# Four convolution blocks on one core: hats on ScalarE, an x load moved, kept residual sums, no memsets behind image 0's gathers

## The chip, the cores and the metric

The kernel runs on one core of a Trainium2 chip. The metric is the device time of one execution in microseconds (us). Runs of the kernel before: 623.04, 625.24 and 625.51, median 625.24. A profile is taken of one more execution.

## The reference

x has 4 images of 512 channels and 32 x 32 pixels (the 4 images are the kernel's N, 1024 pixels its HW, a half 512 pixels). Four blocks follow each other:

- L0, a deformable block: a 1x1 convolution to 128 channels with scale, bias and Relu; a 3x3 convolution gives 18 offsets per pixel; for each of 9 taps the 128 channels are sampled bilinearly at the displaced position, and a 3x3 convolution is applied to the samples; Relu; a 1x1 convolution back to 512; plus x, Relu.
- L1, local self-correlation: for each pixel the products with its 5x5 neighbours, summed over 512 channels, normalised; a 1x1 convolution over the 512 channels and the 25 correlations; Relu.
- L2 and L3, bottlenecks: 1x1 to 128, 3x3, 1x1 to 512, each scaled; plus the block's input; Relu.

The bilinear weight of a corner is a product of two hats: the hat of row y0 is max(0, min(1 - f, 1 + f)) = max(0, 1 - |f|) with f the distance of the position from y0, the one of y0 + 1 is max(0, 1 - |1 - f|); the columns likewise. A position outside the image gets a zero weight by that.

## The kernel before

**Order.** All work is a list of items, `ORDER`, such as `gather.0.3.1` or `ex.3.2.0.1` (kind, image, then layer, half, chunk or tap). The list is written out, some 1520 items. Each engine walks it and issues its own kinds, so an engine's items stand in the list's order, and an item that waits holds up what is behind it on its engine. Waits are on semaphores. `BANK` gives 5 PSUM banks and `SLOT` the 4 slots of an SBUF ring to items in the order of the list; an item waits until the former user of its bank or slot is done (for a stored tile: until its store has landed).

**L0.** For each image, `conv1` (L636 on TensorE) makes the 128 channels per half, `taps` and `shift` the offsets, `index` (VectorE, L1021 to L1034, 8 steps) the cells and the index list of the gathers, `positions` (VectorE, from L1041) the distance, the hats and the 4 weights per sample. `table` writes the pixels to DRAM (image 0 from ScalarE's queue, the others from SyncE's). Then come 18 units per image (2 halves x 9 taps). A unit has 4 tiles of 128 pixels; an item `gather` issues two of them. GpSimd issues each tile as an indirect DMA of 256 KB (L573, 128 rows of four corners) into one of 12 slots (three units), followed by a tick, a one-element addition (L578), and behind the last tile of a unit two memsets of 120 elements (L583, the pauses). ScalarE weighs the first corner (`weigh`, L869), VectorE adds the other three (`blend`, L1143, 12 operations per unit), TensorE transposes (`turn`, L700), ScalarE copies (`sampT`, L877), TensorE multiplies (`tap`, L711). After 9 taps `hid` (ScalarE, L883) and four `out0` (TensorE, L719) close a half.

**L1 to L3.** Values are held as a high and a low part (fp32r), and a product is three matmuls (L600 to L602). `xsum`, `xhigh`, `xlow` split L0's output. `gram`, `copies`, `win`, `root`, `norm`, `corrT` and `gsT` make the correlations, `mixA` and `mixB` the 1x1 convolution of L1. In L2 and L3, `red` is the 1x1 convolution to 128 channels (12 matmuls per half), `redval`, `redhigh` and `redlow` its Relu and split; `cvA` (18 matmuls) and `cvB` (9) the 3x3 convolution; `cvval` and `cvhigh` (ScalarE, L936, L941) and `cvlow` (VectorE, L1184) its Relu and split. `ex` is the 1x1 convolution to one 128-channel chunk of a half: two matmuls with the identity add the residual's high and low parts (L787), three more the product. In L2, `exval` and `exhigh` (ScalarE) and `exlow` (VectorE) follow. In L3, `final` adds the bias and applies the Relu, on ScalarE for half 0 and on VectorE for half 1 (L1196), and `store` (SyncE, L529) writes the tile out.

**Overlap.** Image i+1's L0 is interleaved with L1 to L3 of image i. Image 3's L1 to L3 have nothing beside them. SyncE's queue holds the x loads (1 MB per half, L488), the weights, the tables of images 1 to 3, the residual x and the stores. At the start it issues image 0's x, seven weights (the last two L2's and L3's `w3`, 256 KB each), waits for image 0's table, issues w2, w3 and the correlation weights, and then walks the list, in which `xload.1.1` is the first item.

## Time and profile before

| | us |
|---|---|
| median of 3 runs | 625.24 |
| profiled execution | 620.96 |
| its span | 619.2 |
| TensorE busy (matmuls) | 570.1 |
| VectorE busy | 440.6 |
| GpSimd busy | 398.0 |
| ScalarE busy | 325.3 |

Busy times are those of the profiled execution. Matmuls are pipelined and overlap in the records, so TensorE's busy time is longer than the work that it is fed. PE is TensorE, PEld its weight load, DVE VectorE, ACT ScalarE, POOL GpSimd, SP SyncE; a q behind the name is the engine's queue of DMA issues. A record is given as start, duration, engine, line, operation, output<-inputs. Where a row has an arrow at its end, the engine was idle before it for so long, and the arrow names what it waited for.

### The profile page before, as it was taken

To read this page: it belongs to the slowest core of one execution; us is meant where nothing else is said; L and a number is where in the kernel's file an instruction comes from. 1 tells how busy PE (TensorE), PEld (TensorE's weight loads), DVE (VectorE), ACT (ScalarE), POOL (GpSimd) and SP (SyncE) were. 2 spreads that over 40 slices of the span, in tenths; PEclk is the share of its full clock that TensorE was granted. 3 is DMA by queue.
4 is the path that set the end of the run, shared out by engine and by line. 5 is a ranking of instruction groups with operands and counts; after the bars stand their busy time and mean duration, and the time that the engine had idled before them with its cause. 6 is when DMAs were issued, how large, how long until landed. Compare 5 with 4: busy or idle time off the path is not lost.

```text
span 619.2 us, 8913 instructions
## 1 busy us (share of the span) xinstructions
PE 570.1 (92%) x2574; PEld 423.7 (68%) x2574; DVE 440.6 (71%) x1289; ACT 325.3 (53%) x702; POOL 398.0 (64%) x742
## 2 busy tenths in 40 slices
...
DMA packets 48034, 110.08 MB, mean 178 GB/s; under 512 B 7655, under 2 KB 15911, under 8 KB 47858
## 3 DMA queue, kind: packets, MB, share of 16 engines
...
q14 instruction: 27, 0.22, 0.1%
...
## 4 chain that ended last, share of the span: by engine, by line
PE 60%; POOL 15%; DMA 9%; DVE 8%; issue 4%; ACT 3%; POOLq 0%; DVEq 0%; ACTq 0%
PE bank L600 13%; PE bank L602 13%; PE bank L601 13%; POOL patch L573 11%; DMA patch<-patch_tables,idx_all 6%; PE bank L711 6%; DVE samp L1143 4%; PE bank L787 4%; POOL tick L578 3%; PE bank L719 3%; PE bank L700 3%; DMA patch<-patch_table,idx_all 3%; PE bank L636 2%; PE bank L757 1%; PE bank L623 1%
## 5 line engine op out<-in xcount | busy, mean ns | idle before, releaser
L1143 DVE SCALAR_TENSOR_TENSOR samp<-patch,wgt_all,samp 128x128 f32<-128x128 f32 x864 | 241.9, 347 | 37.3 <-ACT samp L869 34.4
L573 POOL DMA_INDIRECT patch<-patch_tables,idx_all x216 | 220.4, 1020 | 40.1 <-DVE samp L1143 10.5
L869 ACT ACTIVATE samp<-patch,wgt_all 128x128 f32<-128x128 f32 x288 | 103.3, 396 | 101.7 <-DMA patch<-patch_tables,idx_all 48.4
L573 POOL DMA_INDIRECT patch<-patch_table,idx_all x72 | 71.1, 988 | 30.5 <-DVE idx_all L1034 19.7
L578 POOL TENSOR_TENSOR tick<-tick 1x1 f32<-1x1 f32 x288 | 77.6, 270 | 5.0
L711 PE MATMUL bank<-sampT,w 128*128 128x512 f32 x144 | 70.9, 598 | 3.5 <-ACT sampT L877 3.5
L700 PEld LDWEIGHTS bank<-ident_r,samp 128*128 128x128 f32 x288 | 36.4, 146 | 30.4 <-DVE samp L1143 14.3
L600 PE MATMUL bank<-x_high,l1w_high 128*128 128x512 f32 x128 | 53.5, 418 | 3.2 <-issue 2.8
L877 ACT ACTIVATE sampT<-bank 128x512 f32<-128x512 f32 x72 | 41.5, 588 | 25.1 <-PE bank L700 20.9
L700 PE MATMUL bank<-ident_r,samp 128*128 128x128 f32 x288 | 43.8, 284 | 10.9 <-ACT sampT L877 7.4
L601 PE MATMUL bank<-x_low,l1w_high 128*128 128x512 f32 x128 | 51.0, 398 | 0.0
L602 PE MATMUL bank<-x_high,l1w_low 128*128 128x512 f32 x128 | 50.9, 397 | 0.0
L719 PE MATMUL bank<-hid,w 128*128 128x512 f32 x64 | 33.2, 636 | 9.1 <-ACT hid L883 4.8
L1184 DVE TENSOR_TENSOR h_low<-ring,h_high 128x512 fp32r<-128x512 f32 x16 | 11.1, 691 | 39.6 <-ACT h_high L941 39.5
L711 PEld LDWEIGHTS bank<-sampT,w 128*128 128x128 f32 x144 | 25.6, 192 | 18.0 <-issue 11.5
L600 PE MATMUL bank<-x_high 128*128 128x256 f32 x128 | 37.0, 289 | 0.0
L636 PE MATMUL bank<-xa,w 128*128 128x512 f32 x64 | 30.9, 631 | 6.2 <-DMA xa<-in_x 5.9
L602 PE MATMUL bank<-x_high,x_low 128*128 128x256 f32 x128 | 36.2, 283 | 0.0
L601 PE MATMUL bank<-x_low,x_high 128*128 128x256 f32 x128 | 36.2, 283 | 0.0
L901 ACT ACTIVATE corr<-bank 32x320 f32<-32x320 f32 x64 | 27.4, 427 | 10.5 <-PE bank L602 9.2
L787 PE MATMUL bank<-xs_high,ident_r 128*128 128x512 f32 x64 | 30.7, 479 | 0.6 <-DVE h_low L1184 0.5
L600 PEld LDWEIGHTS bank<-x_high,l1w_high 128*128 128x128 f32 x128 | 24.6, 192 | 9.4 <-issue 4.9
...
## 6 DMA issues: line engine op xcount, KB each, us to landing
x_whole<-in_x SPq DMA_DIRECT2D x32, 256.0 KB, 5.4
out_y<-ring SPq DMA_DIRECT2D x32, 256.0 KB, 2.7
...
patch_tables<-midT SPq DMA_DIRECT2D x11, 256.0 KB, 5.3
xa<-in_x SPq DMA_DIRECT2D x8, 256.0 KB, 6.2
patch<-patch_table,idx_all POOLq DMA_INDIRECT x72, 5.3
...
```

The lines of the kernel that those rows point to most:

```text
L573: pool.indirect_dma_start(patch[:, n % SLOTS].rearrange("p a c -> p (a c)"), None, patches_n if i else patches_0, bass.IndirectOffsetOnAxi ...
L578: pool.tensor_tensor(tick[:, 1:2], tick[:, 0:1], tick[:, 0:1], ALU.add).then_inc(ticked, 1)
L600: pe.matmul(ps, w[0], a[0], start=start, stop=False)
L601: pe.matmul(ps, w[0], a[1], start=False, stop=False)
L602: return pe.matmul(ps, w[1], a[0], start=False, stop=stop)
L636: last = pe.matmul(ps[:], w1[:, c, :], xa[:, c, h * HALF:(h + 1) * HALF], start=c == 0, stop=c == KC - 1)
L700: last = pe.transpose(bank[TURN_BANK + u % 2][:, t * P:(t + 1) * P], samp[:, n % SAMPS, t, :], ident)
L711: pe.matmul(bank[TAP_BANK][:], w2[:, k, :], sampT[:, (UNITS * i + u) % SAMPS, :], start=k == 0, stop=k == TAPS - 1).then_inc(tap_done, 1)
L719: pe.matmul(ps[:], w3[:, m * P:(m + 1) * P], hid[:], start=True, stop=True).then_inc(out0_done, 1)
L787: pe.matmul(ps[:], ident_r[:], xs[p][:, m, h * HALF:(h + 1) * HALF], start=p == 0, stop=False)
L869: act.activation(samp[:, n % SAMPS, t, :], patch[:, g % SLOTS, 0, :], ACT.Copy, scale=wgt_all[:, i, (HT * h + t) * TAPS + k, 0:1]).then_in ...
L1143: dve.scalar_tensor_tensor(o_, g_, w_, o_, ALU.mult, ALU.add).then_inc(blended, 1)
```

## The change

- Hats: `positions` on VectorE loses the five operations that make the hats. The distance `far` becomes the ninth step of `index`. A new item `hats` on ScalarE makes the hats with four operations (Abs twice, Relu twice). The first gather of an image waits for eight of the nine steps of `index`.
- Image 1's x, half 1: SyncE issues it ahead of w2, w3 and the correlation weights.
- Pauses: in image 0 no memsets stand behind a unit's last gather; the ticks stay. In images 1 to 3 nothing changes.
- Kept residual, image 3 alone: for L3's eight `ex` and for the four `ex` of L2's chunks 0 and 1, the two identity matmuls are left out. GpSimd adds the high and the low part of the residual (`keep`, 12 operations of 128x512) into a tile that lies where the low part lay, once `red` has read it. In L2 VectorE adds product, bias and kept sum (`exsum`), ScalarE makes the high part with a Relu, VectorE the low part. In L3 VectorE adds (`add`), ScalarE applies the Relu in place (`final`), and SyncE stores.
- Order: the whole list is new (1547 items).

```
 ORDER = """
...
+pixels.0.0 shift.0 pixels.0.1 table.0.0 table.0.1 scale.0 scale.1 index.0 gather.0.0.0 hats.0 turnw.0 positions.0
+turnw.1 split.1 gather.0.0.1 split.4 split.3 split.5 gather.0.1.0 weigh.0.0.0 splitlow.5 blend.0.0.0 gather.0.1.1
+weigh.0.0.1 w3turn conv1.1.1 blend.0.0.1 xload.1.0 gather.0.2.0 weigh.0.1.0 gather.0.2.1 turn.0.0 xload.2.1 w3scale
...
+redval.3.3.1 redhigh.3.3.1 keep.3.3.0.2 redlow.3.3.1 cvB.3.3.0 keep.3.3.0.0 keep.3.3.1.1 cvA.3.3.1 cvval.3.3.0
+keep.3.3.1.2 keep.3.3.0.1 cvhigh.3.3.0 cvlow.3.3.0 ex.3.3.0.0 ex.3.3.0.1 add.3.0.0 ex.3.3.0.2 add.3.0.1 final.3.0.0
+cvB.3.3.1 add.3.0.2 store.3.0.0 final.3.0.1 store.3.0.1 final.3.0.2 store.3.0.2 ex.3.3.0.3 cvval.3.3.1 cvhigh.3.3.1
+add.3.0.3 cvlow.3.3.1 final.3.0.3 ex.3.3.1.0 store.3.0.3 ex.3.3.1.3 add.3.1.0 ex.3.3.1.2 add.3.1.3 final.3.1.0
+ex.3.3.1.1 add.3.1.2 store.3.1.0 final.3.1.3 add.3.1.1 store.3.1.3 final.3.1.2 store.3.1.2 final.3.1.1 store.3.1.1
...
+def kept_sum(i, layer, m):
+
+    return i == KEPT and (layer == 3 or m < KEPT_TILES)
...
             sp.wait_ge(tabled[0], table_dmas(0))
+            sp.wait_ge(conv1_done, nth(("conv1", 0, 1)))
+            load_x(1, 1)
             for t, d in ((flat(w2), w2t), (w3[:], w3t)):
...
-                        pool.wait_ge(index_done, INDEX_STEPS * nth(("index", i)))
+                        pool.wait_ge(index_done, INDEX_STEPS * nth(("index", i)) - 1)
...
-                        for _ in range(PAUSES if t == HT - 1 else 0):
+                        for _ in range(PAUSES if i and t == HT - 1 else 0):
...
+                elif it[0] == "keep":
+                    _, i, layer, h, m = it
+                    cols = slice(h * HALF, (h + 1) * HALF)
+                    pool.wait_ge(red_done, nth(("red", i, layer, h)))
+                    pool.tensor_tensor(kept[:, m, cols], xs[0][:, m, cols].bitcast(fp32),
+                                       xs[1][:, m, cols].bitcast(fp32), ALU.add).then_inc(keep_done, 1)
...
-                    for p in range(2):
+                    alone = kept_sum(i, layer, m)
+                    for p in range(0 if alone else 2):
                         pe.matmul(ps[:], ident_r[:], xs[p][:, m, h * HALF:(h + 1) * HALF], start=p == 0, stop=False)
...
+                elif kind == "hats":
+                    i = it[1]
+                    act.wait_ge(index_done, INDEX_STEPS * nth(("index", i)))
+                    if i:
+                        act.wait_ge(a_step, (A_STEPS - INDEX_STEPS) * nth(("positions", i - 1)))
+                    first = 4 * (nth(it) - 1)
+                    act.activation(hat[:, 0], far[:], ACT.Abs).then_inc(hats_done, 1)
+                    act.activation(hat[:, 1], far[:], ACT.Abs, bias=1.0, scale=-1.0).then_inc(hats_done, 1)
+                    for d in range(2):
+                        act.wait_ge(hats_done, first + d + 1)
+                        act.activation(hat[:, d], hat[:, d], ACT.Relu, bias=1.0, scale=-1.0).then_inc(hats_done, 1)
...
+                elif kind == "final" and it[1] == KEPT:
+                    made = ("add", *it[1:])
+                    act.wait_ge(add_done, nth(made))
+                    act.activation(slot(made), slot(made), ACT.Relu).then_inc(last_done, 1)
...
-                link(dve.tensor_tensor(far[:], pos[:], cell[:], ALU.subtract))
-                link(dve.tensor_scalar(hat[:, 0], far[:], -1.0, 1.0, ALU.mult, ALU.add), False)
-                link(dve.tensor_scalar(hat[:, 1], far[:], -1.0, 2.0, ALU.mult, ALU.add))
-                link(dve.scalar_tensor_tensor(hat[:, 0], far[:], 1.0, hat[:, 0], ALU.add, ALU.min), False)
-                link(dve.tensor_tensor(hat[:, 1], far[:], hat[:, 1], ALU.min))
-                link(dve.tensor_scalar(hat[:], hat[:], 0.0, None, ALU.max))
+                dve.wait_ge(hats_done, 4 * nth(("hats", image)))
...
+                elif kind in ("exsum", "add"):
+                    _, i, h, m = it
+                    layer = 2 if kind == "exsum" else 3
+                    bias = bn[:, 3, 2 + m:3 + m] if layer == 2 else prm[:, L3_B3 + m:L3_B3 + m + 1]
+                    wait_slot(dve, it)
+                    dve.wait_ge(keep_done, nth(("keep", i, layer, h, m)))
+                    dve.wait_ge(ex_done, nth(("ex", i, layer, h, m)))
+                    dve.scalar_tensor_tensor(slot(it), at_bank(("ex", i, layer, h, m))[:], bias,
+                                             kept[:, m, h * HALF:(h + 1) * HALF], ALU.add,
+                                             ALU.add).then_inc(exsum_done if layer == 2 else add_done, 1)
```

Of the lists that the excerpt does not show: in ScalarE's, `hid.2.1` followed `weigh.3.4.0` and now follows `weigh.3.2.1`, while `hid.1.1` and `hid.3.0` stay behind `weigh.2.1.0` and `weigh.3.11.0`. In L2 of image 3, TensorE's old list has `cvA.3.2.1` behind `cvB.3.2.0`, the new one ahead of it; in L3 it is the other way round.

## Rows read from the trace of the kernel before

**Rows 1.** Stretches: length, PE, PEld, DVE, ACT, POOL busy (count), clock, DMA share, GB/s

```profile
24.35:56.71 32.36, 20.63 (x76) 12.71 (x77) 21.03 (x63) 13.98 (x29) 28.68 (x51) 0.76 0.99 352
56.71:134.52 77.81, 61.43 (x285) 43.68 (x284) 65.98 (x228) 38.40 (x91) 67.93 (x131) 0.88 0.81 254
134.52:478.00 343.48, 331.18 (x1518) 247.67 (x1517) 285.50 (x831) 203.75 (x461) 296.99 (x539) 0.99 0.65 195
...
522.00:576.00 54.00, 54.00 (x282) 45.53 (x281) 25.28 (x49) 19.26 (x38) 0.00 (x0) 1.00 0.00 1
```

**Rows 2.** Groups of instructions on GpSimd: count, busy us, mean ns, idle before

```profile
L573 POOL DMA_INDIRECT patch<-patch_table,idx_all x72 | 71.1, 988 | 30.5 <-DVE idx_all L1034 19.7 <-DVE samp L1143 1.6 <-issue 1.1
...
L552 POOL MEMSET l1g<- 96x512 f32 x1 | 0.5, 528 | 0.0
...
L547 POOL TENSOR_SCALAR_AFFINE_SELECT ident_f<-ident_f 128x128 f32<-128x128 f32 x1 | 0.3, 294 | 0.2 <-POOL ident_f L545 0.2
```

**Rows 3.** The page's first line

```profile
span 619.2 us, 8913 instructions
```

**Rows 4.** Timeline of GpSimd around a pause: start us, us, engine, line

```profile
59.35 0.97 POOL L573 DMA_INDIRECT patch<-patch_table,idx_all  x1
...
60.79 0.97 POOL L573 DMA_INDIRECT patch<-patch_table,idx_all  x1
...
62.61 1.05 POOL L573 DMA_INDIRECT patch<-patch_table,idx_all  x1 [0.16 <-DVE samp L1143]
```

**Rows 5.** Timeline of VectorE: index of image 0, scaling of a weight

```profile
20.82 0.31 DVE L1021 TENSOR_TENSOR pos<-bank,offb_t 128x144 f32<-128x144 f32 x1 [7.66 <-PE bank L670]
...
25.92 0.87 DVE L1115 TENSOR_SCALAR l3w_whole<-l3w_whole,prm 128x128 f32<-128x128 f32 x4
```

**Rows 6.** Groups of instructions on ScalarE

```profile
L805 ACT ACT_TABLE_LOAD x1 | 1.3, 1283 | 2.1 <-DVE bn L978 2.1
L849 ACT ACTIVATE w_s<-bank,prm 128x128 f32<-128x128 f32 x4 | 1.1, 361 | 0.0
```

**Rows 7.** Timeline of the queues: weight load, first gather, image 1's x

```profile
8.09 0.47 SPq L497 DMA_DIRECT2D l3w_whole<-in_l3w  x1
...
24.35 1.23 POOL L573 DMA_INDIRECT patch<-patch_table,idx_all  x1 [19.70 <-DVE idx_all L1034]
...
24.61 0.41 SPq L488 DMA_DIRECT2D xa<-in_x  x1
```

**Rows 8.** DMA issues: queue, count, KB each, median us to landing

```profile
out_y<-ring SPq DMA_DIRECT2D x32, 256.0 KB, 2.7
...
patch<-patch_table,idx_all POOLq DMA_INDIRECT x72, 5.3
...
l3w_whole<-in_l3w SPq DMA_DIRECT2D x1, 256.0 KB, 11.2
```

**Rows 9.** One microsecond after image 0's table, columns as in rows 1

```profile
22.00:23.00 1.00, 0.00 (x0) 0.00 (x0) 0.86 (x4) 0.82 (x2) 0.00 (x0) 1.00 0.08 22
```

**Rows 10.** Timeline of TensorE, one ex of the last layer

```profile
614.52 0.39 PE L787 MATMUL bank<-xs_high,ident_r 128*128 128x512 f32 x1
...
614.98 0.39 PE L600 MATMUL bank<-h_high,l3w_high 128*128 128x512 f32 x1
```

**Rows 11.** Timeline of ScalarE and VectorE in the last stage

```profile
604.07 0.78 ACT L936 ACTIVATE ring<-bank,prm 128x512 f32<-128x512 f32 x1 [9.50 <-PE bank L602]
...
605.54 0.69 DVE L1184 TENSOR_TENSOR h_low<-ring,h_high 128x512 fp32r<-128x512 f32 x1 [10.25 <-ACT h_high L941]
...
615.95 0.75 DVE L1196 TENSOR_SCALAR ring<-bank,prm 128x512 f32<-128x512 f32 x1 [0.41 <-PE bank L602]
```

**Rows 12.** Waits of TensorE: us in total, times, longest us

```profile
PE bank L719 <- ACT hid L883: 4.8, 1, 4.8
...
PE bank L787 <- DVE h_low L1184: 0.5, 1, 0.5
```

**Rows 13.** Groups of instructions on VectorE

```profile
L1148 DVE SCALAR_TENSOR_TENSOR x_whole<-bank,prm,x_whole 128x512 f32<-128x512 f32 x32 | 23.3, 746 | 7.2 <-PE bank L719 6.8
```

More of the change, by code:

```diff
@@ L100 @@
-redhigh.0.3.1 gather.1.16.0 redlow.0.3.1 out0.1.0.3 turn.1.13 tap.1.11 turn.1.12 cvB.0.3.0 blend.1.14.0 xsum.1.0.3
-gather.1.16.1 sampT.1.13 xhigh.1.0.0 weigh.1.15.0 xhigh.1.0.3 blend.1.14.1 cvA.0.3.1 cvval.0.3.0 sampT.1.12
-weigh.1.15.1 xlow.1.0.3 gather.1.17.0 xsum.1.0.2 cvhigh.0.3.0 weigh.1.16.0 cvlow.0.3.0 blend.1.15.0 gather.1.17.1
-blend.1.15.1 ex.0.3.0.0 turn.1.14 final.0.0.0 weigh.1.16.1 sampT.1.14 ex.0.3.0.1 blend.1.16.0 store.0.0.0 res.1.1.0
-gather.2.0.0 ex.0.3.0.2 final.0.0.1 weigh.1.17.0 blend.1.16.1 store.0.0.1 res.1.1.3 cvB.0.3.1 final.0.0.2 store.0.0.2
@@ new lines @@
+table.2.1 res.0.0.3 res.0.0.0 mid.3.1 gather.0.9.0 conv1.3.0 blend.0.7.1 sampT.0.4 weigh.0.8.0 gather.0.9.1 tap.0.4
+turn.0.7 splitlow.6 blend.0.8.0 mid.3.0 tapped.2.1 weigh.0.8.1 midT.3.1 tap.0.5 gather.0.10.0 blend.0.8.1 midT.3.0
+turn.0.6 pixels.3.0 sampT.0.6 tap.0.6 taps.3.1 weigh.0.9.0 turn.0.8 tapped.2.2 blend.0.9.0 gather.0.10.1 shift.2
+weigh.0.9.1 hats.1 gather.0.11.0 sampT.0.8 blend.0.9.1 positions.1 sampT.0.7 weigh.0.10.0 tap.0.7 gather.0.11.1
+tap.0.8 weigh.0.10.1 blend.0.10.0 index.2 gather.0.12.0 hid.0.0 blend.0.10.1 weigh.0.11.0 out0.0.0.0 out0.0.0.3
@@ new lines @@
+out0.1.0.0 redval.0.3.0 exlow.0.1.0 redhigh.0.3.0 blend.1.12.0 gather.1.14.1 red.0.3.1 sampT.1.11 redlow.0.3.0
+xsum.1.0.0 xsum.1.0.1 blend.1.12.1 xhigh.1.0.0 gather.1.15.0 cvA.0.3.0 redval.0.3.1 xsum.1.0.3 redhigh.0.3.1
+weigh.1.13.0 redlow.0.3.1 weigh.1.13.1 blend.1.13.0 gather.1.15.1 weigh.1.14.0 weigh.1.14.1 xhigh.1.0.3 blend.1.13.1
+turn.1.12 cvA.0.3.1 weigh.1.15.0 gather.1.16.0 blend.1.14.0 blend.1.14.1 weigh.1.15.1 gather.1.16.1 blend.1.15.0
+xlow.1.0.3 cvB.0.3.0 blend.1.15.1 cvB.0.3.1 gather.1.17.0 cvval.0.3.0 cvhigh.0.3.0 cvlow.0.3.0 turn.1.13 cvval.0.3.1
@@ new lines @@
+gather.3.0.0 turn.2.14 out0.2.0.2 blend.2.16.0 sampT.2.14 cvB.1.3.0 xsum.2.0.2 gather.3.0.1 xsum.2.0.0 cvA.1.3.1
+cvval.1.3.0 cvhigh.1.3.0 weigh.2.16.1 xhigh.2.0.2 cvlow.1.3.0 xlow.2.0.2 gather.3.1.0 sampT.2.13 weigh.2.17.0
+weigh.2.17.1 xhigh.2.0.0 blend.2.16.1 blend.2.17.0 xlow.2.0.0 ex.1.3.0.2 gather.3.1.1 ex.1.3.0.3 final.1.0.2
+store.1.0.2 ex.1.3.0.1 final.1.0.3 blend.2.17.1 gather.3.2.0 store.1.0.3 turn.2.15 final.1.0.1 ex.1.3.0.0 weigh.3.0.0
+store.1.0.1 res.2.0.3 blend.3.0.0 tap.2.12 tap.2.13 turn.2.16 final.1.0.0 gather.3.2.1 weigh.3.0.1 store.1.0.0
@@ new lines @@
+weigh.3.1.0 blend.3.0.1 cvB.1.3.1 sampT.2.16 sampT.2.15 blend.3.1.0 gather.3.3.0 out0.2.0.3 cvval.1.3.1 cvhigh.1.3.1
+cvlow.1.3.1 xsum.2.0.3 weigh.3.1.1 tap.2.14 out0.2.0.1 turn.2.17 blend.3.1.1 turn.3.0 gather.3.3.1 ex.1.3.1.1
+sampT.2.17 weigh.3.2.0 xhigh.2.0.3 ex.1.3.1.3 weigh.3.2.1 final.1.1.1 store.1.1.1 gather.3.4.0 tap.2.15 final.1.1.3
+tap.2.16 xlow.2.0.3 store.1.1.3 xsum.2.0.1 tap.2.17 blend.3.2.0 xhigh.2.0.1 ex.1.3.1.0 gather.3.4.1 sampT.3.0 hid.2.1
+ex.1.3.1.2 weigh.3.3.0 xlow.2.0.1 final.1.1.0 store.1.1.0 turn.3.1 final.1.1.2 out0.2.1.1 gather.3.5.0 blend.3.2.1
@@ new lines @@
+out0.3.0.3 redhigh.2.2.0 weigh.3.11.1 out0.3.0.1 red.2.2.1 redlow.2.2.0 blend.3.10.1 blend.3.11.0 gather.3.13.1
+cvA.2.2.0 redval.2.2.1 redhigh.2.2.1 gather.3.14.0 weigh.3.12.0 blend.3.11.1 xsum.3.0.3 weigh.3.12.1 redlow.2.2.1
+gather.3.14.1 turn.3.10 blend.3.12.0 cvA.2.2.1 weigh.3.13.0 sampT.3.10 xhigh.3.0.3 blend.3.12.1 sampT.3.9 weigh.3.13.1
+gather.3.15.0 blend.3.13.0 turn.3.11 cvB.2.2.0 weigh.3.14.0 gather.3.15.1 cvval.2.2.0 turn.3.12 cvhigh.2.2.0
+gather.3.16.0 weigh.3.14.1 sampT.3.11 cvlow.2.2.0 tap.3.9 cvB.2.2.1 ex.2.2.0.3 cvval.2.2.1 cvhigh.2.2.1 cvlow.2.2.1
```

333 lines of the change are left out of this document (165 added, 168 removed).

## Prediction, made before the changed kernel was run

> **What bounds the kernel now.** I read the table of stretches first, then the idle time of TensorE, then the records of the three stretches that the change touches. Two resources set the end, one after the other. In image 0 (24 to 135 us) it is the stream of gathers: GpSimd issues four per tap, and from 56.71 to 134.52 it is busy 67.93 of 77.81 us while TensorE is busy 61.43, at a mean clock of 0.88 [rows 1]. The 72 gathers of image 0 have 30.5 us of idle time before them, 19.7 of it ahead of the first one, and only 1.6 us go to VectorE giving back a slot [rows 2]: the stream runs at GpSimd's own pace. From 134.52, where image 1's first gather starts, to 478 us TensorE is the bound (331.18 of 343.48 us), and after the gathers it does not pause: 54.00 of 54.00 us from 522 to 576 [rows 1]. So a microsecond taken from image 0's gathers starts the full stage a microsecond earlier, and one taken from TensorE's work at the end comes off the end, until a chain behind it is late.
>
> The span is 619.2 us and its execution 620.96, so 1.8 us lie around it [rows 3]. The runs have a median of 625.24, which is 4.3 above that execution. I make the sum against 620.96 and take the same difference off 625.24.
>
> **The memsets behind the gathers of image 0.** With a tick behind it the next gather starts 1.44 us after the last (59.35 to 60.79); with the tick and two memsets it is 1.82 (60.79 to 62.61) [rows 4]. A tap's pause costs 0.38 us, and 18 taps 6.8. From 24.35 to 56.71 the DMA engines are busy 0.99 of the time, so there a faster stream only queues: I count nothing for those five taps. From 56.71 on they are busy 0.81 [rows 1], and 13 taps x 0.38 = 4.9 us is the term. The bounds are 0 (the transfers take it back) and 6.8. What must keep up: VectorE is busy 65.98 of 77.81 us in that stretch, 85%; in 72.9 us that is 90%, less what the hats give back. Behind image 0 TensorE has 12.3 idle us in 343, so the work that comes free earlier is taken up as it comes.
>
> **Hats.** VectorE loses five operations of 144 columns per image; the nearest row has four operations of 128 columns in 0.87 us [rows 5], so about 1.1 us. ScalarE gains four, at the 0.36 us of a 128-column one [rows 6] 1.4 us, and VectorE's products now wait for them. In image 0 the first weigh needs a gather, which is issued at 24.35 [rows 7] and lands 5.3 us later in the median [rows 8]; hats and products are through before that. In images 1 to 3 the weights are needed some six taps later or more. Gathers wait for eight of nine index steps, so the moved subtraction is not ahead of them. Cost 0; if the cover were gone, 1.4 us ahead of a weigh. The trace has no Abs. ScalarE's last table load, 1.283 us, is the one for the root at the start, and Copy, Relu and Sqrt follow for the whole kernel without another [rows 6]. From below Abs is free, from above each image needs a load there and one back, 2.6 us. I take 0, as three functions already share that table. The Trainium skill's page "ScalarE: Activation LUTs", section "Table sets: the hidden batching unit", says that cheap functions such as relu, copy and abs come with every set; by that rival D below falls away and the sum stays; no trace of before can show it.
>
> **Image 1's x forward.** SyncE now issues half 1 of image 1's x right behind the table of image 0, ahead of w2 and w3, instead of at 24.61 [rows 7]. The DMA engines are busy 0.08 from 22 to 23 us [rows 9], so up to 1.9 us of transfer move into a hole. But TensorE's new order has w3turn ahead of conv1.1.1, and w2 and w3 now stand behind 1 MB of x, so conv1.1.1 still waits for the same bytes. The stream of gathers does not wait for it. I take 0, bounds -1.9 and +1. In VectorE's order the scaling of both last weights is now ahead of image 0's index. The later one is issued at 8.09 [rows 7] and lands 11.2 us later, at 19.3 [rows 8]; its four operations take 0.87 [rows 5], which ends at 20.2, and index 0 starts at 20.82 [rows 5]. Cost 0, with 0.6 us to spare; past that every microsecond delays the first gather by one.
>
> **The kept residual.** In image 3, four of the eight ex of layer 2 and all eight of layer 3 lose their two identity matmuls. From 614.52 to 614.98 two of them pass [rows 10]: 0.46 us, and 12 x 0.46 = 5.5 us less on TensorE. Three things come back.
> First, cover. cvB of half 0 must pass cvval, cvhigh and cvlow before an ex: 604.07 to 606.23 [rows 11], about 2.5 us from the last matmul fed. In layer 3, cvB of half 1 (2.2 us) covers it, and TensorE waits 0.5 [rows 12]. The new order has that situation in layer 2, where cvA.3.2.1 used to cover: +0.5. In layer 3 it lets cvA.3.3.1 cover half 0, -0.5, but behind cvB.3.3.1 there is only ex.3.3.0.3, three matmuls or 0.7 us. Half 1's chain needs 2.5, and on VectorE its cvlow stands behind add.3.0.3, 0.1 more: a wait of 1.9. Net +1.9.
> Second, the end. Each add is one VectorE operation with a PSUM and an SBUF input; the same form takes 0.75 us [rows 13]. The last four ex are 0.7 us apart, so VectorE trails by 0.25, and a Relu on ScalarE (0.78 by the nearest row [rows 11], plus 0.1) now stands between the last sum and its store: +1.1. Before, the last sum started at 615.95 [rows 11] and the span ended 2.5 us after it.
> Third, GpSimd's 12 sums of 128x512, which no row shows. Below, a memset of 96x512 takes 0.53; above, four times the 128x128 select, 1.18 [rows 2]. Layer 3's eight then take 4.2 to 9.4 us. They start when red.3.3.1 is done, and the add that needs the last comes 45 matmuls of 0.24 and two ex later, 12.3 us: nothing, up to 1.5 us each. I take the upper price, as a sum reads two inputs.
> add.3.0.3 also waits for the store of add.3.0.0, since the ring has four slots. A store lands in 2.7 us [rows 8], which puts it level with ex.3.3.0.3; a late one delays cvlow one for one, up to 1 us.
> Tail: -5.5 + 1.9 + 1.1 = -2.5, bounds -4 (half of the new waits hidden) and 0.
> The Trainium skill's page "SBUF — State Buffer", section "SBUF: two separate sides", says that a GpSimd operation reading SBUF and a VectorE operation with two SBUF inputs exclude each other for a whole instruction. Here redlow and cvlow would each wait for a sum; cvA's matmuls cover all but the first redlow; it would lose a sum of up to 1.2 us, and the tail by that rule would be -1.3.
>
> **The rewritten order.** Every engine's list is new, and the profile of before prices none of it. I count 0, with 3 us to both sides.
>
> **Sum.** -4.9 - 2.5 = -7.4: 613.6 against 620.96, and 617.8 against the median.
>
> **Rivals.**
> A. The stream takes the pauses back: VectorE, at 85 to 90%, or full DMA queues hold the slots. For it: 0.99 of DMA in the first five taps. Against it: 1.6 us of waiting for slots in 72 gathers. Only the tail is left: 625.24 - 2.5 = 622.7.
> B. All covers hold and the DMA hole is used: -6.8 - 1.9 - 4 = -12.7, so 612.5. For it: POOL paces all 18 taps. Against it: the DMA share.
> C. Slower: ScalarE's list is in order, and TensorE once waited 4.8 us for hid, ahead of out0 [rows 12], when hid.2.1 stood behind a weigh of image 3. If the new list does this at hid.1.1, hid.2.1 and hid.3.0 beyond the old wait, 3 x 4.8 = 14.4 us outweigh 7.4: 617.8 + 14.4 = 632.2. It decides from the second such wait on. Against it: hid.2.1 now follows weigh.3.2.1 instead of weigh.3.4.0. For it: hid.1.1 and hid.3.0 stay behind weighs of a later tap or image, and TensorE, which is to come earlier, would reach them earlier.
> D. Abs brings tables: 4 x 2.6 = 10.3 us on a half-idle ScalarE, half on the path: 617.8 + 5.1 = 622.9.
>
> **How the numbers follow.** My case 0.50, own range 614 to 621.5; A 0.19, B 0.17, C 0.11, D 0.03. About 0.5% (3.1 us) is what a measurement of this kernel can tell from no change: faster is my case and B, 0.67; A and D are within it, 0.22; slower is C, 0.11. The range 609.5 to 627 holds my case with its bounds, A, D and most of B; C lies outside.
>
> **What would show it.** The first gather of image 1 starts near 129 instead of 134.5, gathers inside image 0 stay at 1.3 to 1.45 us across taps; no table load behind the root's; first gather of image 0 within 0.5 us of 24.35; in the tail two waits of TensorE, 0.5 and 1.9 us, and the Relu of the last tile behind its add. The prediction is wrong if image 1's first gather has not moved, if TensorE's idle time from there to the last gather exceeds 12.3 us by much, or if a sum on GpSimd takes over 1.5 us.

## The result, and the profile after

The changed kernel takes 602.81 us (median; 600.28 to 606.55) against 624.42 us of the kernel before in the same comparison: ratio 0.966, 95% interval 0.963 to 0.969. That is 21.6 us faster, where 7.4 were forecast. The two profiled executions lie closer together: 620.96 and 603.86 us, spans 619.2 and 602.0, a difference of 17.2.

The stretches of the changed kernel, cut at its own gathers (columns as in [rows 1]); the last line runs from hid.3.1 to the end of the span:

```profile
24.19:53.57 29.38, 18.25 (x51) 10.51 (x52) 17.76 (x55) 13.76 (x33) 26.02 (x40) 0.77 0.97 345
53.57:128.58 75.01, 63.64 (x312) 45.21 (x311) 62.66 (x212) 44.44 (x108) 66.36 (x104) 0.93 0.87 281
128.58:470.14 341.56, 334.24 (x1535) 250.37 (x1534) 286.22 (x835) 206.09 (x466) 294.56 (x538) 1.00 0.65 195
503.26:602.00 98.74, 93.00 (x438) 74.56 (x436) 46.54 (x75) 40.07 (x70) 16.50 (x12) 0.99 0.07 27
```

Against [rows 1], the sixth unit of gathers starts at 53.57 instead of 56.71, image 1's first gather at 128.58 instead of 134.52. At the end of a unit the next gather now comes 1.31 us after the last, where [rows 4] had 1.82:

```profile
57.70 0.97 POOL L597 DMA_INDIRECT patch<-patch_table,idx_all  x1
...
59.01 0.97 POOL L597 DMA_INDIRECT patch<-patch_table,idx_all  x1
```

From image 1's first gather to the last gather TensorE is without work for 7.32 us instead of 12.30, at a clock of 1.00. On GpSimd (count, busy us, mean ns, idle before; compare [rows 2]):

```profile
L597 POOL DMA_INDIRECT patch<-patch_table,idx_all x72 | 70.7, 982 | 30.2 <-DVE far L1086 19.5
L613 POOL TENSOR_TENSOR kept<-xs_high,xs_low 128x512 f32<-128x512 f32 x12 | 16.5, 1407 | 100.2 <-PE bank L632 100.2
```

Three marks cut every profiled execution into parts that can be compared between kernels: **A**, from the start of the span to image 1's first gather; **B**, from there to hid.3.1, the last ScalarE step of image 3's L0; **C**, from hid.3.1 to the end of the span. A, B and C below are read from the records of the one profiled execution of each kernel, in us. The ratio is to the kernel before as it ran in the same comparison (there its medians were 622.2 to 624.5), with its 95% interval.

| kernel | list | median | ratio | A | B | C |
|---|---|---|---|---|---|---|
| before | old | 624.4 | 1 | 134.5 | 382.7 | 101.9 |
| before_hid | old, hid.2.1 moved | 623.7 | 0.999 [0.997, 1.002] | 135.3 | 384.6 | 101.9 |
| before_res | old, loads early | 622.1 | 0.997 [0.994, 1.000] | 137.8 | 383.6 | 101.9 |
| before_hid_res | old, both | 622.3 | 0.998 [0.995, 1.002] | 134.6 | 383.9 | 101.9 |
| before_fill | old, hid.2.1 and matmuls moved | 625.7 | 1.002 [0.999, 1.004] | 136.2 | 385.1 | 101.9 |
| order_early | new up to gather 2.0 | 622.6 | 0.998 [0.995, 1.001] | 136.8 | 381.4 | 101.9 |
| before_nopause | old, no memsets | 615.5 | 0.984 [0.980, 0.987] | 128.9 | 383.7 | 101.9 |
| before_both | old, no memsets, hid.2.1 moved | 616.3 | 0.985 [0.979, 0.992] | 128.9 | 383.5 | 101.9 |
| order_late3 | new from gather 3.0 | 618.6 | 0.995 [0.991, 0.998] | 137.0 | 375.4 | 103.5 |
| order_late | new from gather 2.0 | 617.2 | 0.989 [0.985, 0.992] | 137.2 | 374.7 | 103.4 |
| order_mid | new from gather 2.0 to 3.10 | 616.1 | 0.989 [0.985, 0.993] | 138.8 | 375.3 | 102.0 |
| order_alone | new | 616.9 | 0.987 [0.983, 0.990] | 138.0 | 372.7 | 103.3 |
| after_pause | new | 610.4 | 0.981 [0.976, 0.986] | 136.4 | 372.8 | 98.8 |
| after_nores | new | 608.8 | 0.977 [0.973, 0.982] | 127.5 | 374.9 | 103.4 |
| after | new | 602.8 | 0.966 [0.963, 0.969] | 128.6 | 374.7 | 98.75 |
| after_again (the same) | new | 604.0 | 0.968 [0.964, 0.971] | 128.0 | 375.6 | 98.8 |
| after_xback | new | 605.1 | 0.971 [0.967, 0.975] | 129.6 | 373.8 | 98.8 |
| after_hatsdve | new | 603.0 | 0.966 [0.962, 0.970] | 129.8 | 373.2 | 98.8 |
| after_resback | new, loads late | 608.4 | 0.973 [0.969, 0.977] | 130.0 | 378.4 | 98.8 |
| after_tail | new, end rewritten | 604.7 | 0.968 [0.964, 0.972] | 127.7 | 374.5 | 98.25 |

C repeats to 0.2 us wherever the end of the list is the same. B takes two levels, 381 to 385 with the old list from gather 3.0 to 3.10 and 373 to 376 with the new one there (after_resback lies between). A is 134.5 to 138.8 with the memsets and 127.5 to 130.0 without. So the gain has three parts: memsets (A, from 136.6, the mean of the eleven kernels that have them, to 128.3, the mean of after and after_again) 8.3 us, list (B, from a mean of 384.0 of the first five kernels to 375.1) 8.9, tail (C) 3.2; together 20.4, where the medians show 20 to 21.6 for the two runs of the changed kernel.

### The profile page after: what moved, and what is told of

It is laid out like the page before. It is cut to its first block, busy times and chain, and to the rows that moved or that the text cites. A ratio compares the mean times of both kernels' runs of the same rounds, so it can differ in the third digit from the quotient of the medians.

```text
span 602.0 us, 8850 instructions
## 1 busy us (share of the span) xinstructions
PE 562.1 (93%) x2550; PEld 417.4 (69%) x2550; DVE 442.6 (74%) x1277; ACT 326.9 (54%) x718; POOL 408.7 (68%) x718
## 3 DMA queue, kind: packets, MB, share of 16 engines
q10 hardware_dynamic: 2672, 1.41, 0.8%
## 4 chain that ended last, share of the span: by engine, by line
PE 68%; POOL 20%; DVE 4%; issue 3%; DMA 2%; ACT 2%; POOLq 0%; DVEq 0%; ACTq 0%
PE bank L630 15%; PE bank L632 15%; PE bank L631 15%; POOL patch L597 15%; PE bank L741 7%; POOL tick L602 5%; PE bank L818 4%; PE bank L730 3%; PE bank L749 3%; DMA patch<-patch_tables,idx_all 2%; PE bank L787 1%; DVE samp L1189 1%; PE bank L666 1%; PE bank L653 1%; DVE ring L1250 1%
## 5 line engine op out<-in xcount | busy, mean ns | idle before, releaser
L911 ACT ACTIVATE samp<-patch,wgt_all 128x128 f32<-128x128 f32 x288 | 101.6, 396 | 75.4 <-DMA patch<-patch_table,idx_all 31.8
L613 POOL TENSOR_TENSOR kept<-xs_high,xs_low 128x512 f32<-128x512 f32 x12 | 16.5, 1407 | 100.2 <-PE bank L632 100.2
L602 POOL TENSOR_TENSOR tick<-tick 1x1 f32<-1x1 f32 x288 | 79.2, 275 | 5.0
L666 PE MATMUL bank<-xa,w 128*128 128x512 f32 x64 | 32.6, 661 | 2.8 <-DMA xa<-in_x 2.8
L749 PE MATMUL bank<-hid,w 128*128 128x512 f32 x64 | 31.3, 609 | 2.0 <-issue 2.0
L630 PE MATMUL bank<-hp_high,l2w_high 128*128 128x512 f32 x72 | 30.1, 417 | 0.0
```

Of the source, the lines that this page charges most:

```text
L602: pool.tensor_tensor(tick[:, 1:2], tick[:, 0:1], tick[:, 0:1], ALU.add).then_inc(ticked, 1)
L630: pe.matmul(ps, w[0], a[0], start=start, stop=False)
L666: last = pe.matmul(ps[:], w1[:, c, :], xa[:, c, h * HALF:(h + 1) * HALF], start=c == 0, stop=c == KC - 1)
L749: pe.matmul(ps[:], w3[:, m * P:(m + 1) * P], hid[:], start=True, stop=True).then_inc(out0_done, 1)
L911: act.activation(samp[:, n % SAMPS, t, :], patch[:, g % SLOTS, 0, :], ACT.Copy, scale=wgt_all[:, i, (HT * h + t) * TAPS + k, 0:1]).then_in ...
```

## The experiments

**What is in the list, what in the memsets.** The first theory was that the rest of the gain is the wait of 4.8 us for hid.2.1 [rows 12], which the changed kernel does not have.

before_hid:

```diff
 ... sampT.2.17 weigh.3.2.1 tap.2.15
+hid.2.1
 weigh.3.3.0 ... weigh.3.3.1 gather.3.5.1 weigh.3.4.0
-hid.2.1
 blend.3.3.1 weigh.3.4.1 out0.2.1.0
```

> The kernel before with one item moved: hid.2.1 stands ahead of weigh.3.3.0 in ScalarE's list instead of behind weigh.3.4.0. Theory 1 (the gain beyond the forecast is this one wait: 4.8 us of TensorE standing still at 393.4, and its clock at 0.55 for about 5 us behind it): 6 to 8 us faster than before, about 617, and no idle time ahead of out0.2.1. Theory 2 (the earlier gathers bring it, the wait is only where TensorE's lead shows): within 1 us of before, the wait turns up elsewhere. Theory 3 (it is spread over the whole new list): 0 to 2 us faster.

Measured 623.67 us, ratio 0.999. The first theory falls as it stood: hid.2.1 starts at 392.85 instead of 397.66, and no gain shows.

before_nopause:

```diff
-for _ in range(PAUSES if t == HT - 1 else 0):
+for _ in range(PAUSES if i and t == HT - 1 else 0):
```

> The kernel before, old list, without the memsets in image 0 alone. Image 1's first gather near 128.5 in every theory. Theory 1: 5 to 7 us faster (618 to 619), with the wait ahead of out0.2.1 still there, as ScalarE's weighs and hid move together. Theory 2: 11 to 14 us faster (611 to 613), the wait ahead of out0.2.1 gone. Theory 3: 4 to 7 us faster.

Measured 615.53 us, 9 less, where the three theories had 5 to 7, 11 to 14 and 4 to 7. A is 128.9; B and C stay, and so does the wait for hid (5.0 us).

before_both, the two edits together:

```diff
-hid.2.1   (behind weigh.3.4.0)
+hid.2.1   (ahead of weigh.3.3.0)
-for _ in range(PAUSES if t == HT - 1 else 0):
+for _ in range(PAUSES if i and t == HT - 1 else 0):
```

> Both edits: no memsets in image 0 and hid.2.1 ahead of weigh.3.3.0. Theory 1: the sum, 12 to 14 us faster (610 to 612). Theory 2: as without the memsets alone. Theory 3: 5 to 8 us faster.

Measured 616.28 us, no more than the memsets alone.

order_alone is the changed kernel with its other parts taken back:

```diff
-KEPT, KEPT_TILES = N - 1, 2
+KEPT, KEPT_TILES = N, 2
-range(PAUSES if i and t == HT - 1 else 0)
+range(PAUSES if t == HT - 1 else 0)
-load_x(1, 1)   # ahead of w2 and w3
+xload.1.1      # ahead of xload.1.0 in the list
-hats.0 hats.1 hats.2 hats.3
+the hats in positions, on VectorE, as before
```

> The changed kernel's list with the code of before: memsets in image 0, hats on VectorE, image 1's x behind the weights, identity matmuls in all of image 3. Theory 1: 6 to 8 us faster than before (616 to 618), with no wait ahead of out0.2.1. Theory 2: within 1 us of before. Theory 3: 6 to 9 us faster, with idle time saved in more than one place.

Measured 616.94 us. The list alone brings 7.6 us, with every gather of image 0 as late as before (A 138.0), and with no wait for hid.

**Where in the list.** order_late takes the old list up to gather.2.0.0 and then what is left in the new sequence; order_early the reverse. The kernel is otherwise the one before.

```diff
 ... the old list up to gather.2.0.0
-... its own rest
+... the same items in the sequence of the new list
```

> The kernel before with its own list up to the first gather of image 2, and behind that point the rest in the sequence of the new list; memsets, hats, x and identity matmuls are as before. The whole new list alone took 616.9 us against 624.5. Theory 1 (the gain of the list lies in images 2 and 3, where the kernel before had its wait of 4.8 us ahead of out0.2.1 and the half clock behind it, and moving hid.2.1 alone only passed the wait on to image 3's samples): 617 us, no wait of TensorE over 2 us between 264 and 480 us, and hid.3.1 near 511 instead of 517. Theory 2 (the gain comes from images 0 and 1, where work is pulled forward so that less is left behind the gathers): 624 us, with the wait for hid still there or another of its size. Theory 3 (the gain is spread along the list): 620 to 621.

Measured 617.15 us, ratio 0.989.

> The counterpart: the new list up to the first gather of image 2, behind it the rest in the sequence of the list before; nothing else of the change. Theory 1: 624 us, with the wait ahead of out0.2.1 near 4.8 us. Theory 2: 617 us. Theory 3: 620 to 621. If both halves come to 617, one alone is enough and the gains don't add; if both stay at 624, only the two together give it.

Measured 622.57 us, ratio 0.998. So images 2 and 3 hold most of it (B is 374.7 in order_late and 381.4 in order_early). What happens there shows in windows of 5 us of the three kernels (columns as in [rows 1]: length, PE with its count, PEld, DVE, ACT, POOL, clock, DMA share). Before:

```profile
388.00:393.00 5.00, 5.00 (x30) 3.67 (x29) 2.69 (x8) 0.80 (x2) 4.43 (x9) 1.00 1.00 353
393.00:398.00 5.00, 0.69 (x6) 0.48 (x5) 3.20 (x12) 2.25 (x6) 4.39 (x10) 0.77 0.95 347
398.00:403.00 5.00, 4.52 (x9) 2.27 (x10) 3.29 (x12) 2.17 (x6) 4.32 (x9) 0.55 0.62 175
```

before_hid:

```profile
393.00:398.00 5.00, 4.84 (x31) 3.53 (x29) 2.11 (x7) 1.73 (x4) 4.34 (x8) 1.00 1.01 375
398.00:403.00 5.00, 1.05 (x5) 1.09 (x6) 4.20 (x16) 2.98 (x7) 4.42 (x10) 0.82 0.70 230
403.00:408.00 5.00, 5.00 (x11) 2.31 (x10) 1.95 (x5) 1.26 (x3) 4.29 (x10) 0.50 0.62 176
```

order_late:

```profile
393.00:398.00 5.00, 5.00 (x29) 3.56 (x28) 4.78 (x12) 2.32 (x6) 4.43 (x9) 1.00 0.88 272
398.00:403.00 5.00, 5.00 (x27) 3.69 (x26) 3.79 (x12) 4.25 (x11) 4.43 (x9) 1.00 0.67 197
403.00:408.00 5.00, 5.00 (x44) 5.00 (x44) 4.89 (x19) 2.91 (x7) 4.46 (x9) 1.00 0.54 160
```

In the kernel before, TensorE stands for over 4 us, and the clock granted in the 5 us behind is 0.55, close to the lower of its two levels (1.2 of 2.4 GHz): 9 matmuls in 5 us. With hid.2.1 moved the hole and the half clock come 5 us later, and with the same price: 4.79 idle and 0.45 of 4.52 us lost to the clock before, 6.8 in all; 4.11 and half of 5.00, 6.6, then. In before_hid the wait has another name. It stands ahead of turn.3.2, for a sample of image 3:

```profile
PE bank L700 <- DVE samp L1143: 4.1, 1, 4.1
```

With the new list both windows are full at clock 1.00.

**Which step of the list.** Two single causes were tried in the old list. before_fill gives TensorE work for that wait:

```diff
 (hid.2.1 ahead of weigh.3.3.0, as in before_hid)
 out0.2.1.0 ... out0.2.1.2 blend.3.4.1
+out0.2.1.1 out0.2.1.3 xsum.2.1.1 xsum.2.1.0 mixA.2.0.2
 turn.3.2 tap.3.0 turn.3.3
-out0.2.1.1 xsum.2.1.1 xsum.2.1.0 out0.2.1.3 mixA.2.0.2
```

> The kernel before with three things moved in its list and nothing else: hid.2.1 ahead of weigh.3.3.0, as in the run that moved it alone, and out0.2.1.1, out0.2.1.3 and mixA.2.0.2 (with the two xsum that free their banks) ahead of turn.3.2, as the new list has more of image 2's work there. Theory 1 (the gain of the new list needs both: ScalarE must not hold hid.2.1 back, and TensorE must have image 2's work ahead of the turns whose samples have not come, where the run with hid.2.1 alone waited 4.1 us at 397.8): about 16 matmuls of 0.24 us, 3.9 us, fill that wait; 618 to 620, and no wait of TensorE over 1.5 us between 380 and 480 us. Theory 2 (TensorE is behind the stream of gathers in any case and each wait that is removed is passed on): 623 to 624, with the 4 us found at a later turn of image 3.

Measured 625.68 us, ratio 1.002. TensorE's waits from 365 to 425 us in that run:

```profile
PE bank L600 <- DVE x_whole L1148: 2.8, 1, 2.8
PE bank L787 <- DVE h_low L1184: 2.8, 1, 2.8
PE bank L600 <- DVE x_low L1155: 1.7, 1, 1.7
```

The filling work was late itself: mixA waited 2.8 us for a bank that xsum gives back, and another product 1.7 us for xlow; both stand behind image 3's blends in VectorE's list. So this run does not decide the theory it was made for. It leaves one candidate that no run tries alone: in the new list VectorE makes the four xsum.2.1 ahead of blend.3.3.0, in the old one, and in before_fill, behind blend.3.4.1.

The other cause is the residual loads. The queue of SyncE in the kernel before, around the same time:

```profile
375.72 0.34 SPq L529 DMA_DIRECT2D out_y<-ring  x1
376.16 0.38 SPq L523 DMA_DIRECT2D x_whole<-in_x  x1
379.21 5.23 SPq L529 DMA_DIRECT2D out_y<-ring  x4
384.53 0.38 SPq L523 DMA_DIRECT2D x_whole<-in_x  x1
385.09 1.50 SPq L529 DMA_DIRECT2D out_y<-ring  x2
386.68 0.52 SPq L523 DMA_DIRECT2D x_whole<-in_x  x1
388.70 0.33 SPq L529 DMA_DIRECT2D out_y<-ring  x1
389.13 0.42 SPq L523 DMA_DIRECT2D x_whole<-in_x  x1
```

Four loads of image 2's residual stand among eight stores of image 1, and from 388 to 393 us the DMA engines are 1.00 busy. The new list issues those loads eleven to thirteen units of gathers earlier.

before_res, and before_hid_res with hid.2.1 moved as well:

```diff
 ... res.2.0.3 ... res.2.0.1
+res.2.1.0 res.2.1.1 res.2.1.2 res.2.1.3
 ... store.1.0.2
-res.2.1.1
 ... store.1.1.0 ... 
-res.2.1.0
 ... store.1.1.2 ...
-res.2.1.2 ... res.2.1.3
```

> The kernel before with the four loads of image 2's residual half 1 (res.2.1.0 to res.2.1.3) issued right behind those of half 0 (gather 2.8), as the new list does near gather 2.9, and not among the eight stores of image 1 (gathers 3.2 to 3.5); nothing else. Theory 1 (those four loads of 256 KB and the stores fill the DMA engines, 0.96 to 1.00 busy from 385 to 395 us; the gathers of image 3 land late, so the weigh ahead of hid.2.1 is late and TensorE waits 4.8 us): the DMA share of 385 to 395 us falls below 0.9, the wait for hid shrinks to 2 us or less, 619 to 621. Theory 2 (the wait comes only from ScalarE's place for hid.2.1): 623.8, wait unchanged. Theory 3 (image 1's last finals on VectorE, which stand ahead of image 3's blends, hold the gathers): 623 to 624, and the gathers still take 14.9 us from tap 2 to tap 4 of image 3.

Measured 622.10 us, ratio 0.997 [0.994, 1.000]. The DMA engines are busy 0.86 from 385 to 395 us, where the kernel before has 0.98, and the wait for hid is 3.4 us instead of 4.8: the loads are a part of it, less than the first theory had.

> Both single edits of the list before together: hid.2.1 ahead of weigh.3.3.0 and the four residual loads early. Theory 1 (hid alone gained nothing because turn.3.2 then waited 4.1 us for a sample that the full DMA engines brought late): the wait ahead of turn.3.2 falls under 1.5 us and the time to 617 to 619, most of what the whole new list gives (616.9). Theory 2 and 3: 623 to 624, with the 4 us at turn.3.2 or a later turn.

Measured 622.29 us. The wait has moved again:

```profile
PE bank L700 <- ACT sampT L877: 3.9, 1, 3.9
```

after_resback puts those four loads back among the stores in the changed kernel:

```diff
-res.2.1.0 ... res.2.1.1 ... res.2.1.3 ... res.2.1.2 ...  (near gather 2.9)
+store.1.0.2 res.2.1.1 ... store.1.1.1 res.2.1.0 ... store.1.1.0 res.2.1.2 res.2.1.3
```

> The changed kernel with the same four loads put back among the stores of image 1, near gathers 3.2 to 3.5, nothing else. Theory 1: a wait of TensorE for a sample or for hid comes up between 370 and 400 us, and it takes 606 to 609 against 603.4 (the two medians of the changed kernel are 602.8 and 603.95). Theory 2 and 3: 603 to 604.

Measured 608.44 us: 5 us above the two medians of the changed kernel (602.8 and 604.0), of which part B shows 3.3. TensorE waits there for x_low, behind a sum on VectorE for which the residual comes late:

```profile
PE bank L631 <- DVE x_low L1202: 2.2, 1, 2.2
DVE x_whole L1195 <- DMA x_whole<-in_x: 3.8, 1, 3.8
```

The place of the loads is thus one of the things that the new list needs; in the old list moving them alone shows no clear gain.

order_late3 uses the new sequence only from gather.3.0.0 on, order_mid only from gather.2.0.0 to gather.3.10.0:

```diff
 (order_late3) the old list up to gather.3.0.0
+the rest in the sequence of the new list
 (order_mid) the old list up to gather.2.0.0
+the new sequence up to gather.3.10.0
 the rest in the sequence of the old list
```

> The kernel before with its own list up to the first gather of image 3 and the rest in the sequence of the new list (the four residual loads of image 2's half 1 then follow right behind that gather); nothing else. The late half from image 2's first gather took 617.15 us against 623.8. Theory 1 (the gain is made where image 1's end, image 2's second half and image 3's first taps meet, 365 to 415 us): 617 to 618, no wait of TensorE over 1.5 us from 370 to 480 us. Theory 2 (it is made in image 2's own taps, 250 to 365 us, where work is drawn forward): 621 to 624. Theory 3 (it is made behind 415 us): 617 to 618 here and 621 to 624 in the run beside it.

Measured 618.62 us, ratio 0.995 [0.991, 0.998].

> The kernel before with the sequence of the new list only from image 2's first gather to gather 3.10 (some 252 to 425 us) and its own list ahead of and behind that; nothing else. Theory 1: 617 to 618. Theory 2: 617 to 618. Theory 3: 621 to 624, as the end of image 2 is then as before. With the run beside it the three come apart.

Measured 616.12 us, ratio 0.989 [0.985, 0.993]. Part B is 375.4 and 375.3 in the two, the low level in both, and what they share is the list from gather 3.0 to 3.10, some 365 to 425 us. In this stretch of 60 us TensorE is busy, at a mean clock of:

| kernel | busy of 60 us | clock |
|---|---|---|
| before | 55.21 | 0.94 |
| before_hid | 55.89 | 0.94 |
| before_res | 56.63 | 0.94 |
| before_hid_res | 56.09 | 0.97 |
| before_fill | 52.55 | 0.94 |
| order_early | 55.57 | 0.97 |
| order_late3 | 59.41 | 1.00 |
| order_late | 60.00 | 1.00 |
| order_mid | 60.00 | 1.00 |
| after | 60.00 | 1.00 |
| after_again | 58.27 | 1.00 |
| after_resback | 57.82 | 0.97 |

By the trace the gain of the list is made there. The median of order_late3 shows half of that, 3.6 us, and its interval (up to 5.5 us) leaves out the 6.1 to 7.6 of the others. Its tail is 1.6 us longer than that of before (C 103.5), which order_mid does not have; the rest is open, and nine of its other eleven executions are slower than the profiled one (617.7 us). Open too is which items of the stretch suffice. Shown is that three edits of the old list, in four runs, do not, and that one of them undone in the new list costs 5 us.

**The parts of the changed kernel by themselves.** after_pause brings the memsets back:

```diff
-for _ in range(PAUSES if i and t == HT - 1 else 0):
+for _ in range(PAUSES if t == HT - 1 else 0):
```

> The changed kernel with the two memsets behind each gather pair of image 0 back, nothing else. By the prediction's step (13 taps of 0.38 us) it loses 4.9 us: 607.7. By the run of the old list without the pauses (9 us): 611.5 to 612. By a theory that the new list hides part of it, as TensorE has other work at hand: 603 to 606. In every case image 1's first gather starts 5 to 7 us later than at 128.58 if GpSimd paces the stream, and near 131 if not.

Measured 610.35 us, 6.4 to 7.5 above the two medians of the changed kernel. A is 136.4, 8 later; B is 2 to 3 us shorter, so a part of what the stream wins in image 0 is given back behind it.

after_nores:

```diff
-KEPT, KEPT_TILES = N - 1, 2
+KEPT, KEPT_TILES = N, 2
-keep.3.*   exsum.3.*   add.3.*   final.3.* (ScalarE)
+exval.3.*  final.3.* in the places of exsum and add
```

> The changed kernel with the identity matmuls of image 3 back in place of the sums on GpSimd and the additions on VectorE, in the same sequence; nothing else. By the prediction's step (2.5 us): 605.3. If the new waits of the tail had cost nothing: 5.5 us, 608.3. If they cost as much as the matmuls took: 603, and then the trace shows TensorE's idle time behind 517 us at least 4 us smaller than the 5.75 us of the changed kernel.

Measured 608.79 us, 4.8 to 6.0 above the changed kernel. C is 103.4 against 98.75: the kept residual is worth 4.6 us with this list. The list by itself makes the tail 1.4 us longer (103.3 in order_alone against 101.9). Of that 1.2 us is a wait of TensorE ahead of half 1's ex in layer 3, which stands in after_nores as in order_alone:

```profile
PE bank L816 <- DVE h_low L1228: 1.2, 1, 1.2
```

Net 3.2.

after_again, the changed kernel without an edit, beside its variants:

> The changed kernel itself, beside its variants: 602.8 again by every theory, within 1 us. If it lies at 604 or above, the steps of the variants against it (7.5 us for the pauses, 6.0 for the identity matmuls) are smaller by the difference.

Measured 603.95 us.

after_xback:

```diff
-            sp.wait_ge(conv1_done, nth(("conv1", 0, 1)))
-            load_x(1, 1)
+xload.1.1 ahead of xload.1.0 in the list
```

> The changed kernel with half 1 of image 1's x back behind the weights, at its place in the list, nothing else. By the prediction's step (conv1.1.1 waits for the same bytes, the gathers do not wait for it; bounds -1 to +1.9): 602.8, within 601.8 to 604.7, and the 10.3 us wait of w3turn for w3 becomes shorter. If the transfer in the hole was worth its length: 604.7 or more. If it stood in the way of the weights: 601 to 602.

Measured 605.06 us (602.43 to 609.86). That is in the band which the expectation gave to a transfer worth its length, but 1.1 us above the changed kernel run beside it, and the two intervals overlap. A is 1.3 us longer than the mean of the two runs of the changed kernel, B 1.3 shorter. So no effect is shown, and one of 1 to 2 us is not excluded. w3turn waits 5.2 us for w3 instead of 10.3, and conv1.1.1 6.3 for x instead of 2.8.

after_hatsdve:

```diff
-INDEX_STEPS, A_STEPS = 9, 13
+INDEX_STEPS, A_STEPS = 8, 18
-hats.0 hats.1 hats.2 hats.3
+distance and five operations on VectorE in positions, as before
```

> The changed kernel with the hats back on VectorE, in five operations per image behind the index, nothing else. By the prediction's step (nothing waits for them): 602.8, within 602 to 604. If VectorE is a bound in image 0, the 1.1 us come back there and image 1's first gather moves from 128.6 to about 129.7: 604. If Abs had cost table loads, it would be faster by up to 5: 598 to 602.

Measured 603.03 us. A is 1.5 us longer, B 1.9 shorter: no effect shows in the sum.

after_tail draws cvB.3.3.1 and VectorE's cvlow.3.3.1 forward:

```diff
-ex.3.3.0.0 ex.3.3.0.1 add.3.0.0 ex.3.3.0.2 add.3.0.1 ... cvB.3.3.1 add.3.0.2 ... ex.3.3.0.3 cvval.3.3.1 cvhigh.3.3.1 add.3.0.3 cvlow.3.3.1
+cvB.3.3.1 ... ex.3.3.0.0 cvval.3.3.1 cvhigh.3.3.1 ex.3.3.0.1 add.3.0.0 ex.3.3.0.2 cvlow.3.3.1 ... add.3.0.1 ... ex.3.3.0.3 ... add.3.0.2
```

> The changed kernel with cvB.3.3.1 ahead of the last four ex of half 0 and VectorE's cvlow.3.3.1 ahead of the additions; nothing else. It bears on the tail's term: there the trace shows one wait of TensorE, 1.62 us for h_low. If that wait stands on the path as the prediction had it, it goes, and with an ex or two of cover left the kernel takes 601.5 to 602 against 603.4. If the chain of additions behind it is the end in any case (VectorE trails and the store follows): 603.4, and the idle time turns up between the last matmul and the end of the span, 4.0 us now.

Measured 604.66 us, no faster in the median. In its trace the wait of 1.62 us is gone, but C is only 0.5 us shorter, 98.25. On VectorE the additions now stand in a row and then wait for a slot of the ring, that is for a store:

```profile
591.74 2.88 DVE L1250 SCALAR_TENSOR_TENSOR ring<-bank,prm,kept 128x512 f32<-128x512 f32 x4
595.27 2.09 DVE L1250 SCALAR_TENSOR_TENSOR ring<-bank,prm,kept 128x512 f32<-128x512 f32 x3 [0.65 <-DMA out_y<-ring]
```

## Why the prediction was right in direction and wrong in size

**The list (0 forecast with 3 us to both sides, 8.9 us measured in B): the step that failed.** "Every engine's list is new, and the profile of before prices none of it" was not so. By itself the list takes 7.6 us off the median (order_alone). In [rows 12] TensorE waits 4.8 us for hid, in the stretch of [rows 1] that I had named TensorE's own, and the prediction itself noted that hid.2.1 moves ahead in ScalarE's list. I used this row for rival C alone, as the price of waits that might be added, and never as a gain. I also did not ask what the clock did behind the wait: the window of 398 to 403 us above has it at 0.55. Wait and clock are 6.8 of the 7.6 us by which B of this profile is above 375.1. The first explanation after the result, that taking this one wait away is enough, was wrong in its turn: in the old list it came back at other places of the same 60 us, and with the new one TensorE stands there for 0 to 1.7 us. Which of the list's moves do that stays open.

**The memsets (4.9 forecast, 6.8 at most; 8.3 in A).** The mechanism was right and the term too small, as the first five units were counted at nothing: the DMA engines are 0.99 busy there. In the mean of the eleven kernels with memsets these five take 32.1 us and the other thirteen 80.4, in the nine without them 29.6 and 75.1. So the thirteen units give 5.3 us where 4.9 were forecast, and the five give 2.5; the share of 0.97 in that stretch of the changed kernel did not hold them back. Why they give more than their 1.9 us of memsets stays open. That image 1's first gather starts at 128.58, as forecast (near 129), is in part luck: the execution that I started from has the earliest such start of the eleven, 134.5 where they have 134.5 to 138.8. Between 0 and 3 us of the term come back behind image 0; rival A in its full form (the stream takes the pauses back) is out.

**The median.** I took the 4.3 us between the profiled execution and the median of before as a constant. But that execution was a short one: its A is 2.1 and its B 1.2 us under the means above, and the changed kernel's profiled execution (603.86) lies 1.1 above its median. Between the two profiled executions the forecast of 7.4 is off by 9.7 us, between the medians by 14.2. The 4.5 between these are no further gain; the parts of 8.3, 8.9 and 3.2 go by means and hold most of them.

**Hats and table (0 forecast).** Right: the run with the hats on VectorE takes the same time. Each of the four operations takes some 0.3 us on ScalarE and no table load follows the root's:

```profile
6.23 1.28 ACT L836 ACT_TABLE_LOAD   x1 [2.00 <-DVE bn L1028]
...
23.69 0.32 ACT L882 ACTIVATE hat<-far 128x144 f32<-128x144 f32 x1 [6.03 <-DVE far L1086]
23.92 0.31 ACT L883 ACTIVATE hat<-far 128x144 f32<-128x144 f32 x1
24.13 0.52 ACT L886 ACTIVATE hat<-hat 128x144 f32<-128x144 f32 x2
```

The rule cited from the Trainium skill's page "ScalarE: Activation LUTs", section "Table sets: the hidden batching unit" (abs comes with every set), agrees with this.

**Image 1's x, and the scalings ahead of the index (0 forecast).** Right: image 0's index starts at 20.67 instead of 20.82 [rows 5], the first gather at 24.19 instead of 24.35 [rows 7], and x back at its place shows no clear effect.

**The tail (2.5 forecast, bounds 0 to 4; 3.2 in C).** Right in the sum, with errors in its terms. The records of its end (start us, us, engine, line):

```profile
592.72 0.78 ACT L978 ACTIVATE ring<-bank,prm 128x512 f32<-128x512 f32 x1 [0.74 <-PE bank L632]
...
592.92 0.40 PE L632 MATMUL bank<-h_high,l3w_low 128*128 128x512 f32 x1
...
593.45 0.75 DVE L1250 SCALAR_TENSOR_TENSOR ring<-bank,prm,kept 128x512 f32<-128x512 f32 x1 [2.14 <-PE bank L632]
...
593.53 0.63 ACT L983 ACTIVATE h_high<-ring 128x512 fp32r<-128x512 f32 x1
...
594.19 0.69 DVE L1230 TENSOR_TENSOR h_low<-ring,h_high 128x512 fp32r<-128x512 f32 x1
...
594.94 0.50 PE L630 MATMUL bank<-h_high,l3w_high 128*128 128x512 f32 x1 [1.62 <-DVE h_low L1230]
...
596.03 2.85 DVE L1250 SCALAR_TENSOR_TENSOR ring<-bank,prm,kept 128x512 f32<-128x512 f32 x4 [1.15 <-PE bank L632]
...
596.82 2.73 ACT L1002 ACTIVATE ring<-ring 128x512 f32<-128x512 f32 x4 [1.95 <-DVE ring L1250]
...
597.60 0.39 PE L632 MATMUL bank<-h_high,l3w_low 128*128 128x512 f32 x1
```

The wait in layer 3 is 1.62 us (1.9 forecast), with cvlow behind an add as described; 1.2 of it stands there without the additions too. The one in layer 2 is 0.1 (0.5 forecast). The row of 0.5 us from which that came [rows 12] was misread: it stands in image 0's layer 3,

```profile
254.37 0.50 PE L787 MATMUL bank<-xs_high,ident_r 128*128 128x512 f32 x1 [0.47 <-DVE h_low L1184]
```

and in image 3's layer 3 the old list waits 0.1 as well, so the term's net of 1.9 did not suffer. From the end of the last matmul to the end of the span it is 4.0 us with the additions and 3.3 in before and in after_nores, so the end costs 0.7 (1.1 forecast). With these, -5.5 + 1.6 + 0.7 gives the 3.2. The sum on GpSimd takes 1.41 us in the mean, above the upper price of 1.18, and three of the twelve take 1.74 to 1.76, over the 1.5 that the prediction named as a sign of being wrong. Nothing waits for them: layer 3's eight take 11.0 us together, and the prediction had 12.3 us of cover for them.

The rule of the Trainium skill's page "SBUF — State Buffer", section "SBUF: two separate sides", by which the tail would have been -1.3, agrees with the trace as a mechanism and not in its price. While GpSimd sums,

```profile
550.87 4.25 POOL L613 TENSOR_TENSOR kept<-xs_high,xs_low 128x512 f32<-128x512 f32 x3 [1.51 <-PE bank L632]
```

VectorE's subtraction of two SBUF tiles takes 1.60 us instead of 0.69 (1.75 for layer 3's half 0):

```profile
549.57 0.69 DVE L1225 TENSOR_TENSOR hp_low<-ring,hp_high 128x512 fp32r<-128x512 f32 x1 [2.65 <-ACT hp_high L971]
552.36 1.60 DVE L1225 TENSOR_TENSOR hp_low<-ring,hp_high 128x512 fp32r<-128x512 f32 x1 [2.10 <-ACT hp_high L971]
```

TensorE's other matmuls cover these, and it does not wait.

**The rivals.** B came nearest (612.5), and one of its three extra terms held: GpSimd paces all 18 taps. The other two, the DMA hole and hidden tail waits, did not make the difference, and it had nothing for the list either. C's mechanism, ScalarE's in-order list, named one of the right places with the wrong sign. D fell.
